# First layer of the second MLP as signs times a two-part float32r input

**Profile.** The page is one execution under the profiler, slowest core; times in us unless marked ns, Lnnn a source line. Parts: engine busy times, 40 slices in busy tenths (PEclk is TensorE's granted clock), DMA queues, the critical chain, the costliest instruction groups (busy, mean ns, idle before and its releaser), DMA issues. The chain is left out here.

```text
span 4112.0 us, 81800 instructions
## 1 busy us (share of the span) xinstructions
PE 3470.7 (84%) x30905; PEld 2015.9 (49%) x30905; DVE 2448.6 (60%) x6156; ACT 1925.4 (47%) x4523; POOL 1483.3 (36%) x1807
## 2 busy tenths in 40 slices
PE   7368789997799888997899878998799988999787
PEld 3235544554446544465445544465444654456444
DVE  6755758367563767457573665637674565737652
ACT  5124435554264444554364542654445443645433
POOL 4223442244323442234423543334522444235311
PEclk9579899998899989998999988999999988999889
DMA  7210240002300221002300023002300024000220
GB/s 241 75 37 14 56 109 23 14 28 48 109 17 24 55 79 52 16 12 63 109 16 25 16 64 94 18 22 55 105 26 15 12 63 110 15 25 22 60 65 6
DMA packets 233602, 207.38 MB, mean 50 GB/s; under 512 B 13776, under 2 KB 214224, under 8 KB 233176
## 3 DMA queue, kind: packets, MB, share of 16 engines
q1 hardware_dynamic: 229168, 192.61, 16.9%
q0 software_dynamic: 3328, 8.39, 0.8%
q10 hardware_dynamic: 720, 1.15, 0.1%
HBM read 123.83 MB, written 77.69 MB: 49 GB/s over the span
## 5 line engine op out<-in xcount | busy, mean ns | idle before, releaser
L2379 ACT ACTIVATE arena<-pb 128x512 f32<-128x512 f32 (+3 forms) x1536 | 664.6, 492 | 240.3 <-PE pb L1605 232.7
L2459 POOL TENSOR_TENSOR arena<-arena,small 128x512 f32<-128x512 f32 x256 | 287.0, 1124 | 461.0 <-DVE small L1781 459.6
L2208 ACT ACTIVATE arena<-arena,small 128x256 f32<-128x256 f32 x512 | 255.8, 500 | 387.4 <-DVE small L1764 387.0
L1605 PE MATMUL pb<-arena 98*32 98x512 bf16 (+3 forms) x4608 | 397.7, 339 | 28.4 <-ACT arena L2379 21.7
L1563 PE MATMUL pb<-arena 96*32 96x128 bf16 (+5 forms) x5280 | 369.3, 278 | 58.5 <-DVE arena L2063 24.0
L1623 PE MATMUL pb<-arena,v 128*17 128x512 f32 (+3 forms) x3072 | 381.7, 497 | 26.8 <-POOL arena L2623 17.4
L2623 POOL TENSOR_SCALAR_AFFINE_SELECT arena<-arena 128x256 f32<-128x256 f32 x512 | 217.2, 428 | 462.6 <-ACT arena L2379 459.4
L2063 DVE TENSOR_REDUCE arena<-pb 128x1 f32<-128x512 f32 x512 | 333.3, 684 | 83.3 <-PE pb L1563 81.9
L1764 DVE CUSTOM_DVE_ANT_0 arena<-pb,wmask 128x256 f32<-128x256 f32 x512 | 195.8, 419 | 223.8 <-PE pb L1300 212.4
L1563 PEld LDWEIGHTS pb<-arena 96*32 96x32 bf16 (+1 forms) x5280 | 184.1, 101 | 254.4 <-issue 79.1
L1300 PE MATMUL pb<-arena 128*128 128x256 f32 x1024 | 276.6, 394 | 4.8 <-issue 3.6
(11 more groups left out here) (332 smaller groups left out, 7006.9 us busy)
## 6 DMA issues: line engine op xcount, KB each, us to landing
arena<-split_q SPq DMA_DIRECT2D x64, 384.0 KB, 3.8
arena<-split_k SPq DMA_DIRECT2D x24, 768.0 KB, 6.6
split_q<-arena SPq DMA_DIRECT2D x64, 192.0 KB, 2.3
split_q<-arena SPq DMA_DIRECT2D x96, 128.0 KB, 2.0
split_k<-arena SPq DMA_DIRECT2D x64, 192.0 KB, 2.4
split_k<-arena SPq DMA_DIRECT2D x96, 128.0 KB, 2.1
arena<-split_k SPq DMA_DIRECT2D x24, 384.0 KB, 8.1
xn<-h_d SPq DMA_DIRECT2D x8, 1024.0 KB, 8.8
```

Source lines behind the costliest of these rows:

```text
L1605: mm = t.matmul(bank[bk][r:r + 32, 0:w_], ka[slot(c, g)][0:KA, h, kt_ * P + r:kt_ * P + r + 32], qa[slot(c, g)][0:KA, h, q0:NH], start=Tru ...
L2208: ins = s.activation(pm[n % 3][:, j], sm[n % 2][:, j], ACT.Exp, bias=nmx[:, 2 * sl + j:2 * sl + j + 1], scale=-1.0, accum_out=sml[:, 2 * s ...
L2379: s.activation(pp[pn % 4][:, h % 2, 0:w_], bank[n % 3][:, 0:w_], ACT.Exp).then_inc(a_exp1, 1)
L2459: g.tensor_tensor(pm[n % 3], pm[n % 3], rcl[:, 2 * sl:2 * sl + 2].unsqueeze(2).broadcast_to([P, 2, 2 * P]), ALU.mult).then_inc(p_norm0, 1)
```

**Old kernel.**

| quantity | value |
|---|---|
| time, median of 3 (lowest to highest) | 4103.46 us (4096.63 to 4116.93) |
| the profiled execution: its time, its span | 4113.75 us, 4112.0 us |
| PE busy | 3470.7 us (84%) |
| VectorE (DVE) busy | 2448.6 us (60%) |
| ScalarE (ACT) busy | 1925.4 us (47%) |
| GpSimd (POOL) busy | 1483.3 us (36%) |
| mean granted TensorE clock | 0.918 of full |
| PE, first layer of the second MLP (L1701), 512 matmul records | 254.5 us |
| chain of waits, share of the span: PE, DVE | 6%, 2% |

**Reference program.**

```python
def _binarize(w):
    alpha = jnp.mean(jnp.abs(w), axis=1, keepdims=True)
    return alpha * jnp.sign(w)            # forward value

bw1 = _binarize(w1)                       # w1: 1024 x 256
h = _layernorm(x) * (1 + cb) + sb         # x: 8 x 1024 x 256
h = gelu(h @ bw1.T + b1)
out = h @ _binarize(w2).T + b2
x = x + gb * out
```

**Modification.**

`w1T` holds only the signs, written as float32r; the scales `alpha1` are applied by GELU's `scale` operand. The input is written as float32 (`hT2x`), copied by ScalarE into a float32r high part (`hT2h`), and VectorE subtracts that from it into a float32r low part (`hT2l`). Each float32 matmul becomes two float32r matmuls into the same bank. `hT2x` and `hT2l` lie in the arena, where the parts written by the chain stage lie too, hence a wait on that stage's stores for `c` 0. The setup copies signs for `w1` and leaves its scaling and addition out. The order of steps is unchanged.

```diff
+F32R = mybir.dt.float32r
+        w1s = w1T[:, :, :].bitcast(F32R)
+        alpha1 = sb("alpha1", [P, FT])
...
-                        ac = al[:, m:m + 1]
+                        ac = alpha1[:, m:m + 1] if m < FT else al[:, m:m + 1]
...
+                        if m < FT:
+                            v.tensor_copy(w, sgn[:, c0:c0 + width]).then_inc(b_add, 1)
+                            yield
+                            continue
                         v.wait_ge(b_alpha, 2 * m + 2)
...
                 for m, (w, width, _) in enumerate(BINARY):
-                    g.wait_ge(b_sign, m + 1)
+                    if m < FT:
+                        continue
+                    g.wait_ge(b_sign, m - FT + 1)
                     g.tensor_tensor(w, w, wtmp[m % 2][:, 0:width], ALU.add).then_inc(b_add, 1)
...
-        hT2 = xh[:, :].rearrange("p (k n) -> p k n", k=KD)
+        hT2x = at(arena, HB + 1536, [KD, NH])
+        hT2h = nc.alloc_sbuf_tensor_at("hT2h", [P, KD, NH], F32R, offset=xh_at)
+        hT2l = nc.alloc_sbuf_tensor_at("hT2l", [P, KD, NH], F32R, offset=arena_at + 4 * (HB + 1536), align_bytes=4)
...
-                    t.wait_ge(a_n2, H + 1)
-                    t.wait_ge(v_n2, H + 1)
+                    t.wait_ge(v_n2, KD * H + KD)
                     for m in range(FT):
...
                         for k in range(KD):
-                            mm = t.matmul(bank[bk], w1T[:, k, m * P:(m + 1) * P], hT2[:, k], start=k == 0, stop=k == KD - 1)
+                            t.matmul(bank[bk], w1s[:, k, m * P:(m + 1) * P], hT2h[:, k], start=k == 0, stop=False)
+                            mm = t.matmul(bank[bk], w1s[:, k, m * P:(m + 1) * P], hT2l[:, k], start=False, stop=k == KD - 1)
                         mm.then_inc(t_w1, 1)
...
-                    v.tensor_scalar(hT2[:, 1], bank[banks[1 % len(banks)]], modc[:, 5 * KD + 1, b:b + 1], modc[:, 4 * KD + 1, b:b + 1],
-                                    ALU.mult, ALU.add).then_inc(v_n2, 1)
+                    v.wait_ge(t_n2, KD * H + 2)
+                    if c == 0:
+                        v.wait_ge(split_out[1][1], 16 * SPLIT_DMAS * (b + 1))
+                    v.tensor_scalar(hT2x[:, 1], bank[banks[1 % len(banks)]], modc[:, 5 * KD + 1, b:b + 1], modc[:, 4 * KD + 1, b:b + 1],
+                                    ALU.mult, ALU.add).then_inc(v_nx, 1)
+                    for k in range(KD):
+                        v.wait_ge(a_n2, KD * H + k + 1)
+                        v.tensor_tensor(hT2l[:, k], hT2x[:, k], hT2h[:, k].bitcast(F32), ALU.subtract).then_inc(v_n2, 1)
                     yield
...
-                    s.activation(hT2[:, 0], bank[banks[0]], ACT.Identity, scale=modc[:, 5 * KD, b:b + 1], bias=modc[:, 4 * KD, b:b + 1]).then_inc(a_n2, 1)
-                    yield
+                    s.wait_ge(t_n2, KD * H + 1)
+                    if c == 0:
+                        s.wait_ge(split_out[1][1], 16 * SPLIT_DMAS * (b + 1))
+                    s.activation(hT2x[:, 0], bank[banks[0]], ACT.Identity, scale=modc[:, 5 * KD, b:b + 1], bias=modc[:, 4 * KD, b:b + 1]).then_inc(a_nx, 1)
+                    yield
+                    for k in range(KD):
+                        s.wait_ge(v_nx if k else a_nx, H + 1)
+                        s.activation(hT2h[:, k], hT2x[:, k], ACT.Copy).then_inc(a_n2, 1)
                     yield
...
-                        s.activation(g1[:, m], bank[banks[m % len(banks)]], ACT.Gelu,
+                        s.activation(g1[:, m], bank[banks[m % len(banks)]], ACT.Gelu, scale=alpha1[:, m:m + 1],
                                      bias=cols[:, C_FB1 + m:C_FB1 + m + 1]).then_inc(a_g, 1)
```

More of the change, by code:

```diff
@@ L378, in adaln_kernel @@
         v1 = sb("v1", [P, T, H1, HD1 + 1])
+        xh_at = nc.sbuf_base
         xh = sb("xh", [P, KD * NH])
@@ L381, in adaln_kernel @@
         small = sb("small", [P, 640])
+        arena_at = nc.sbuf_base
         arena = sb("arena", [P, ARENA])
@@ L838, in two_valued @@
                             yield
+                        if m < FT:
+                            v.tensor_copy(w, sgn[:, c0:c0 + width]).then_inc(b_add, 1)
+                            yield
+                            continue
                         v.wait_ge(b_alpha, 2 * m + 2)
[L840 to L843, removed]
+                        v.wait_ge(r_h[0], 16 * 2)
                         v.scalar_tensor_tensor(out=wtmp[m % 2][:, 0:width], in0=sgn[:, c0:c0 + width], scalar=ac, in1=w, op0=ALU.mult,
@@ L1053, in _ @@
                             i = m % FT
-                            dst = w1T[:, 0:KD, i * P:(i + 1) * P] if m < FT else w2T[:, c0:c0 + nn, i * P:(i + 1) * P]
+                            dst = w1s[:, 0:KD, i * P:(i + 1) * P] if m < FT else w2T[:, c0:c0 + nn, i * P:(i + 1) * P]
                             s.wait_ge(b_turn, n + 1)
@@ L1127, in adaln_kernel @@
         p_const, p_bias2 = sem("p_const"), sem("p_bias2")
-        n_stat, n_var, n_pow, n_out, t_n2, a_n2, v_n2, p_bias, p_btmp = (
-            sem(n) for n in ("n_stat", "n_var", "n_pow", "n_out", "t_n2", "a_n2", "v_n2", "p_bias", "p_btmp"))
+        n_stat, n_var, n_pow, n_out, t_n2, a_nx, a_n2, v_nx, v_n2, p_bias, p_btmp = (
+            sem(n) for n in ("n_stat", "n_var", "n_pow", "n_out", "t_n2", "a_nx", "a_n2", "v_nx", "v_n2", "p_bias", "p_btmp"))
         ones_in, v_b3, t_mx, v_mx, v_nm, v_nms, t_row, v_row, t_s1, a_exp1, p_tri, t_pv1, a_og, t_og, v_rec1, v_oc, t_oc, a_oc, t_o1, v_o1, p_o1 = (
@@ L1462, in norm_half @@
                         mm.then_inc(t_n2, 1)
-                        left[bk] = [(v_n2 if k else a_n2, H + 1)]
+                        left[bk] = [(v_nx if k else a_nx, H + 1)]
                         yield
@@ L1927, in norm_half @@
                     yield
-                    v.wait_ge(t_n2, 2 * H + 2)
-                    v.tensor_scalar(hT2[:, 1], bank[banks[1 % len(banks)]], modc[:, 5 * KD + 1, b:b + 1], modc[:, 4 * KD + 1, b:b + 1],
-                                    ALU.mult, ALU.add).then_inc(v_n2, 1)
+                    v.wait_ge(t_n2, KD * H + 2)
[6 more added lines that the diff above has]
+                        v.tensor_tensor(hT2l[:, k], hT2x[:, k], hT2h[:, k].bitcast(F32), ALU.subtract).then_inc(v_n2, 1)
                     yield
@@ L2299, in norm_half @@
                         yield
-                    s.wait_ge(t_n2, 2 * H + 1)
-                    s.activation(hT2[:, 0], bank[banks[0]], ACT.Identity, scale=modc[:, 5 * KD, b:b + 1], bias=modc[:, 4 * KD, b:b + 1]).then_inc(a_n2, 1)
+                    s.wait_ge(t_n2, KD * H + 1)
+                    if c == 0:
+                        s.wait_ge(split_out[1][1], 16 * SPLIT_DMAS * (b + 1))
+                    s.activation(hT2x[:, 0], bank[banks[0]], ACT.Identity, scale=modc[:, 5 * KD, b:b + 1], bias=modc[:, 4 * KD, b:b + 1]).then_inc(a_nx, 1)
                     yield
+                    for k in range(KD):
+                        s.wait_ge(v_nx if k else a_nx, H + 1)
+                        s.activation(hT2h[:, k], hT2x[:, k], ACT.Copy).then_inc(a_n2, 1)
                     yield
```

**Estimate beforehand.** It took TensorE as the bound where the change acts: 110 us saved, less about 13, 8 and 8 us, leaves about 80; later waits take about 10, leaving 70 us, or 4033 us, between 3995 and 4085 us.

**Effect.** About level: a run takes 0.22% less time than it did.

| | before | after |
|---|---|---|
| time, median of 22 runs each (lowest to highest), us | 4108.74 (4096.63 to 4123.37) | 4101.18 (4089.40 to 4115.93) |
| ratio, 95% interval | | 0.9978 (0.9968 to 0.9989) |
| profiled execution: its time, its span, us | 4113.75, 4112.0 | 4090.72, 4089.0 |
| PE busy, us | 3470.7 | 3394.9 |
| mean granted TensorE clock | 0.918 | 0.911 |

The change made the kernel faster by 0.22%, about 8 us, where 70 us were forecast.

The account below looks back on a forecast made before the run.

Parts of the forecast that it names:

- A float32r matmul is one pass: First MLP layer: 256 float32 matmuls of 0.86 us each become pairs of one-pass float32r matmuls costing 0.43 us, 110 us less.
- The longer way to the first matmul: Before each half's first MLP matmul: added ScalarE copy and VectorE subtraction cost about 13 us in first halves, 8 in second.
- Waits on the faster drained banks: MLP halves: TensorE waits half a microsecond for each wait on banks that are drained faster, 8 us more in all.
- TensorE time taken out around the second halves' MLP: Second halves' MLP: TensorE busy 131.76 of 140 us, VectorE and ScalarE about half, so its savings should mostly shorten the span.
- Later waits: After the MLP: steps stay ordered for the slower MLP, so waits on other engines take about 10 us of the saving.
- The rival that was named: First MLP layer: float32r matmul takes two passes, 0.43 us; nothing saved, 29 us added, 4132 us; slower overall had chance 0.09.

**Why the prediction was wrong.**

The main cause: close behind TensorE stood a second limit in both halves of a batch, ScalarE's table loads in the second halves and VectorE's wait for gathered rows in the first. So a saving on TensorE alone moved the end by 8 us, and 75 us came out only when the other two limits were taken away. With RELU for GELU, which brought the table loads of the launch from 77 to 2, and VectorE's early wait for the gather removed, the change is worth 4094.96 - 4020.24 = 74.7 us; in the real kernel it is worth 4108.74 - 4101.18 = 7.6 us. RELU alone in both kernels left 39.9 us between them; removing the early wait alone took 17.9 us off the changed kernel.

- *A float32r matmul is one pass, and two of them cost 0.43 us in place of 0.86.* The mechanism held. The distance between matmuls is 0.23 us at full clock, so two cost 0.47 us, and 256 x (0.86 - 0.47) is 100 us rather than the 110 forecast.
- *The longer way to the first matmul costs 1.6 us in each first half and 1 us in each second.* Nearly so in the first halves: PE's idle time there grew by 1.34 us, with a copy of 0.63 us and two subtractions of 1.47 us together on the way. Of the seven second halves five showed no such wait and two showed 0.91 us. It was not what decided: with the split and the low part left out, the kernel took 4108.38 us.
- *Waits on the faster drained banks cost half a microsecond each, 8 us.* This term was too small. PE's waits for GELU grew from 0.8 to 24.4 us in the first layer and from 4.1 to 10.8 in the second. They are how the next step's failure shows on TensorE.
- *TensorE time taken out around the second halves' MLP should mostly come out of the span.* This step failed. It was read from a window of 140 us in which ScalarE was busy for half, but the half's MLP fills only 46 of them. In the 20 us of it in which GELU runs, ScalarE was busy for 17.91 of 19.54 us before the change and for 18.64 of 19.46 after, because GELU and the light stage's softmax alternate and every turn loads a table for 1.28 us. Seven second halves took 321.1 us before and 321.3 after; with RELU in place of GELU in both kernels, 314.5 and 272.8.
- *Later waits take about 10 us, since the order is paced for the slower MLP.* This term was mis-sized, and the wait unnamed. In the first halves VectorE's queue reaches the sums of squares of the gathered rows, and stands there until the gather lands, 17 to 18 us after the transposes in both kernels; VectorE's maximum for the attention stands behind, and PE behind that. PE's wait for this maximum went from 18.0 us to 34.5. The last batch, with no gather behind it, kept 4.7 us in its first half (36.7 to 32.0). With RELU in both kernels, letting VectorE pass the gather turned a loss of 4.5 us over the eight first halves, measured in an execution 16 us above its kernel's median, into a gain of 39.0 us.
- The rival that was named, two passes per float32r matmul, did not happen. The one that did, an engine equally full in the short stretch, was not among the stated ways.

The sum closes within a few microseconds once the two limits are gone. PE waited 22.9 us in all for the first matmuls' input instead of 8.6, so of the 100 us an estimated 86 are left, and the halves of the two kernels without the limits differ by 84.3 us. Of these, 77 reached the spans of the profiled executions; where the rest went was not isolated.

The waits also cost clock. After 1.8 us of waiting for ScalarE in a second half, PE's matmuls stood 0.43 us apart instead of 0.23 at a granted clock of 0.50 (1.2 GHz), and over the 23 us in which GELU runs the clock was 0.93 where it had been 1.00. With the table loads gone, the same half ran at 1.00. In the first halves the granted clock went from 0.88 to 0.91 before the change to 0.81 to 0.87 after; but with the early wait removed and GELU kept it was 0.80 to 0.88, and the first halves were 31.6 us shorter than before the change, so the low clock is not what held them.

RELU removed the table loads of GELU and of the softmax that alternates with it, 75 of the launch's 77. The Trainium skill, in "ScalarE: Activation LUTs", section "Table sets: the hidden batching unit", says to batch activations by table set and that relu is in every set; the traces agree, with 77 loads and 2. A load took 1.28 us in every trace, the next activation started 1.29 us after the load did, and where ScalarE had work the load began 0.02 us after the instruction before it ended. The Trainium skill, in "ScalarE: Activation LUTs", section "What ACT_TABLE_LOAD costs", gives about 1283 ns for the load, which agrees, and a drain of about 1380 ns beside it, which is not seen here; the measurement decides.

**What to carry to other kernels.**

Before counting a saving on the busiest engine, take each engine's busy time in the few microseconds where the saving falls, not over the stage: an engine that is half busy over 140 us can be over 90% busy in the 20 us that matter. Then ask which waits have a clock of their own, such as a gather started by an earlier event, and what stands behind them in the same queue. Here the next step is not a faster matmul but GELU tiles kept together, away from the softmax, and the gathered rows read later; neither was tried as an improvement.

**What the runs showed of the hardware.**

From start to start, a float32r matmul with 512 columns took 0.23 us at a granted clock of 1.00 (2.4 GHz) and 0.43 us at 0.50 (1.2 GHz). At the full clock that is about the 0.22 us of a bf16 matmul and a quarter of the 0.86 us of a float32 one. Giving GELU its scale as a tile made the 128x512 activation longer, from a mean of 686 ns to 776 ns (RELU in its place went from 685 to 774); over 128 of them that is 11 us of ScalarE, half of it in the second halves, which ScalarE limits. Fewer matmuls did not make PE's stretch shorter and could make it longer: with half as many float32r matmuls and no split, the seven second halves took 331.5 us against 321.3, at granted clocks of 0.86 to 0.96 against 0.93 to 1.00.
